# Diagonal score blocks of a causal attention pass packed into full PSUM banks

## The chip, the cores and the metric

One core of one Trainium2 chip runs the whole program. The metric is device time in microseconds, the median of several runs; one more execution was profiled. Engines in the trace: PE is TensorE (PEld its weight loads), ACT ScalarE, DVE VectorE, POOL GpSimd, SP SyncE with the DMA queue.

## What is computed

One transformer layer over 2048 tokens of 256 features: layer norm, causal attention with 16 heads of 16 features in 4 key/value groups (queries and keys normalised, scaled and rotated), and beside it a gated FFN with ternary weights. Both are added to the input. The part that the change touches is the attention:

```python
scores = jnp.einsum('bhtd,bhsd->bhts', q_r, k_r) / math.sqrt(hd)
causal = jnp.tril(jnp.ones((T, T), dtype=bool))
scores = jnp.where(causal[None, None], scores, -jnp.inf)
attn = jax.nn.softmax(scores, axis=-1)
y = jnp.einsum('bhts,bhsd->bhtd', attn, v)
```

Scores are kept transposed, keys on the 128 partitions and queries along the columns. The softmax has no maximum subtracted in the usual case; its sum comes out of the values matmul through a column of ones beside each value column.

## The kernel before

**Tiling.** Queries are cut into four chunks (c = 0 to 3) of 512 (`CH`), keys into blocks of 128 (`BLK`), four to a chunk (`BPC`). A pass (c, i) takes the four heads of key/value group i through all the blocks that chunk c may see: 4(c + 1) steps. There are 16 passes and 160 steps. A step of a block ahead of the chunk is full: 512 query columns for each of the four heads. The last four steps of a pass are the diagonal blocks; block d of them is seen only by the queries from column 128d on, so its steps have 512, 384, 256 and 128 columns (`offset`), and the first 128 of these are the triangle that must be masked.

**A step.** "S" (L1026 to L1037): TensorE computes the scores of two heads into the two banks of a PSUM slot, then those of the other two heads into another slot. ScalarE takes the exp of each slot in one instruction (L528) into a ring of three buffers in SBUF (`probs`, `PRING`). GpSimd zeroes the triangle with one affine_select for each exp of a diagonal step (L457). "V" (L1038 to L1055): TensorE multiplies the values with the probabilities of the four heads (L1053) and adds into the pass's accumulator bank. When a pass is done, VectorE copies the accumulator (L861) and SP's queue moves it into another layout by two DMAs.

**Order.** `attention_plan()` (L44) writes the order out by hand; all engines walk the same list, each doing its own share, so every engine stands in order. V of a step stands two steps behind its S (`LAG`). Beside S and V the list holds: "T", a turn (16 or 8 transposes on TensorE, L965 and L969, and a copy out by VectorE or ScalarE), five of which bring the next chunk's queries and keys into the stacks; in chunks 1 and 2 they stand 10, 8, 6, 4 and 2 steps ahead of the chunk's end (`T_LEFT`); "R", a branch at the head of each chunk that isn't taken here; "O", the output projection of the chunk before (L1000), at position 7, 9 and 7 of chunks 1 to 3 (`O_STEP`); "M" and "W" in the last pass, for the FFN's weights.

**Slots.** Three PSUM slots of two banks go round among all users in the order of the list: every half of an S, each T, O, M and W. A user waits until the one three before it has been read out (`FREED`).

**VectorE's side.** After O it adds the projection into x (L833), then squares(c + 2) and rope_a(c + 2) prepare the queries and keys of the chunk after the next; after the copy of pass (c, 0) comes rope_b (L321 to L327), after that of (c, 1) rope_c (L332 to L670), whose L665 releases the first three turns of chunk c + 1 and whose last line the other two (`stack_ready`). In chunks 2 and 3 it quantises FFN weights between (L682 to L699).

Of the kernel before, what the change touches and what calls it, by code (L numbers as in the profile page):

```python
# [38 lines left out]
NT = len(UNITS)  # L39
TURN_IN_0 = {15: 2}  # L40
PAIRS = NBLK // 2


def attention_plan():  # L44

    steps = [(c, i, sb) for c in range(NCH) for i in range(RATIO) for sb in range(BPC * (c + 1))]
    plan = [("T", 0, k) for k in UNITS] + [("R", 0)]
    last0 = BPC * RATIO - 1
    left_1 = list(UNITS)
    first = {}
    for n, (c, i, sb) in enumerate(steps):
        first.setdefault(c, n)

    assert all(step < BPC * (c + 2) + LAG - 1 for c, step in enumerate(O_STEP))  # L60
    for n, (c, i, sb) in enumerate(steps):
        if n == first[c] and c > 0:
            plan.append(("R", c))
        plan.append(("S", n))
        if n >= LAG and n - LAG not in (last0 - 1, last0):
            plan.append(("V", n - LAG))
        for _ in range(TURN_IN_0.get(n, 0)):
            plan.append(("T", 1, left_1.pop(0)))
        if n == last0:

            plan += [("V", n - 1), ("V", n)] + [("T", 1, k) for k in left_1]
        if 0 < c < NCH - 1:
            left = first[c + 1] - 1 - n
            if left in T_LEFT:
                plan.append(("T", c + 1, UNITS[T_LEFT.index(left)]))
        if c > 0 and n == first[c] + O_STEP[c - 1]:
            plan.append(("O", c - 1))
        if c == NCH - 1 and n == first[c] + 54:
            plan.append(("M", 0))
        if c == NCH - 1 and n in (first[c] + 56, first[c] + 58, first[c] + 60):  # L80
            plan.append(("W", (n - first[c] - 56) // 2))
    for n in range(len(steps) - LAG, len(steps)):
        plan.append(("V", n))
    return steps, plan


def layer_kernel(nc, x_d, wq_d, bq_d, wk_d, bk_d, wv_d, bv_d, wo_d, bo_d, alpha_d, wgu_d, wp_d,
# [14 lines left out]
    with ctx:  # L102
# [152 lines left out]


        users = []
        t_no = o_no = w_no = 0

        BY_ACT = [("T", c, UNITS[j]) for c in (0, 1) for j in (1, 3)]  # L260
        for e in plan:
            if e[0] == "S":
                for p in range(2):
                    users.append((("S", e[1], p), (probs_ready, 2 * e[1] + p + 1)))
            elif e[0] == "T":
# [16 lines left out]
        MASKED = {}  # L282
        for n, (c, i, s) in enumerate(steps):
            if s >= BPC * c:
                MASKED[n] = len(MASKED) * 2 + 2
        LASTV = {}
        for n, (c, i, s) in enumerate(steps):
            LASTV[(c, i)] = n
# [4 lines left out]

        def offset(n):
            c, _, s = steps[n]
            return max(0, (s - BPC * c) * BLK)

# [84 lines left out]
        def _(pool):  # L382
# [66 lines left out]
            pool.wait_ge(xh_ready, PAIRS)  # L449
            for n, (c, i, s) in enumerate(steps):  # L450
# [15 lines left out]
                if s == BPC * c + BPC - 1 and i == (0 if c else RATIO - 1):  # L466
# [18 lines left out]
        def _(act):  # L485
# [31 lines left out]
            for e in plan:  # L517
# [35 lines left out]
        def _(dve):  # L553
# [255 lines left out]
            for e in plan:  # L809
# [94 lines left out]
        def _(pe):  # L904
# [102 lines left out]
            for e in plan:  # L1007
# [8 lines left out]
                elif kind == "R":  # L1016
# [4 lines left out]
                    with nc.tensor.If(big > 0):  # L1021
                        if c:
                            n0 = min(n for n, st in enumerate(steps) if st[0] == c)
                            pe.wait_ge(probs_ready, 2 * n0)
                        row_scores(c)
                elif kind == "S":  # L1026
                    n = e[1]
                    c, i, s = steps[n]
                    off = offset(n)
                    for p in range(2):  # L1030
                        u = ("S", n, p)
                        if FREED[u]:
                            pe.wait_ge(*FREED[u])
                        for j in range(2):
                            rows = slice(64 * j, 64 * j + 64)
                            ins = mm(pair(SLOT[u])[:, j, off:CH], kst[rows, i, BLK * s:BLK * (s + 1)],  # L1036
                                     qst[rows, c % 2, RATIO // 2 * i + p, off:CH], start=True, stop=True)  # L1037
                        ins.then_inc(scores_ready, 1)  # L1038
                elif kind == "V":
                    n = e[1]  # L1040
                    c, i, s = steps[n]
                    off = offset(n)
                    if s == 0:
                        if i == 0:
# [16 lines left out]
                elif kind == "W":  # L1061
# [11 lines left out]
                    ins.then_inc(w_turned, 1)  # L1073
            pe.wait_ge(probs_ready, 2 * NSTEP)
            pe.wait_ge(w_turned_out, 3)
# [85 lines left out]
```

## Time and profile before

| | us |
|---|---|
| median of 3 runs (446.71 to 447.96) | 447.01 |
| the profiled execution | 446.48 |
| its span | 444.6 |
| ACT busy | 334.2 |
| PE busy | 395.0 |
| DVE busy | 279.9 |
| exps (L528), 320 instructions | 256.9 |

The first exp stands at 54.89 us, the last values matmul ends at about 347 us; the FFN stage follows to the end. Busy times are unions of the records of an engine. Records of ScalarE overlap by about a tenth of a microsecond when they follow each other without a pause, and a TensorE record includes the time in which the pipeline drains. A number in square brackets behind a row is the idle time of the engine ahead of it and what ended it.

### The profile page before, as it was taken

How to read it: one execution, taken by the hardware profiler on the slowest of the kernel's cores; microseconds unless marked ns; L12 is line 12 of the kernel's file. 1: busy time of each engine (PE TensorE's matmuls, PEld its weight loads, DVE VectorE, ACT ScalarE, POOL GpSimd, SP SyncE). 2: the span in 40 equal slices, each digit the busy share in tenths (PEclk: the TensorE clock that was granted, in tenths of full speed). 3: DMA queues.
4: the chain of work that ended last, by engine and by line, in shares of the span. 5: the costliest groups of instructions: out<-in, count | busy, mean ns of one | idle time of the engine just before them, and what ended most of it. 6: DMA issues, size and time to landing. Idle time of an engine off the chain costs nothing.

```text
span 444.6 us, 7614 instructions
## 1 busy us (share of the span) xinstructions
PE 395.0 (89%) x2916; PEld 156.4 (35%) x2916; DVE 279.9 (63%) x558; ACT 334.2 (75%) x456; POOL 153.1 (34%) x216
## 2 busy tenths in 40 slices
PE   4799588798889998899988989989899899999995
PEld 3465312332222241122221321211223366566664
DVE  3999685728925419993154589867223585766665
ACT  1165378678988969899969799999998655656561
POOL 4576076960322023402020060110201345555452
PEclk9699769799999999999999999999999999999999
DMA  6500001100100000110000011110000000101011
GB/s 212 114 1 0 2 3 59 38 2 1 47 19 9 26 1 0 49 54 19 25 4 24 25 49 50 46 63 10 25 0 1 26 0 1 48 1 49 1 47 49
DMA packets 15563, 13.37 MB, mean 30 GB/s; under 512 B 6048, under 2 KB 12960, under 8 KB 15520
## 3 DMA queue, kind: packets, MB, share of 16 engines
q1 hardware_dynamic: 14272, 12.20, 8.6%
q10 hardware_dynamic: 1248, 0.59, 0.5%
q8 instruction: 28, 0.46, 0.4%
q14 instruction: 15, 0.12, 0.1%
HBM read 6.50 MB, written 2.10 MB: 19 GB/s over the span
## 4 chain that ended last, share of the span: by engine, by line
PE 39%; ACT 32%; issue 14%; DVE 11%; POOL 2%; DMA 1%; POOLq 0%; DVEq 0%; ACTq 0%
ACT probs L528 31%; PE pp L1099 12%; PE pp L1053 10%; PE pp L1036 5%; PE pp L1115 5%; PE pp L1000 3%; POOL probs L457 1%; DMA x<-in_L_attn_x_dram 1%; DVE stats L576 1%; PE pp L965 1%; ACT stacks L301 1%; PE pp L1082 1%; PE pp L1072 1%; DVE probs L797 1%; PE pp L969 1%
## 5 line engine op out<-in xcount | busy, mean ns | idle before, releaser
L528 ACT ACTIVATE probs<-pp 128x1024 f32<-128x1024 f32 (+3 forms) x320 | 256.9, 968 | 30.4 <-PE pp L1036 30.0
L1053 PE MATMUL pp<-probs,vst 128*32 128x512 f32 (+3 forms) x1280 | 153.0, 550 | 3.2 <-POOL probs L457 2.1
L457 POOL TENSOR_SCALAR_AFFINE_SELECT probs<-probs 128x256 f32<-128x256 f32 x128 | 61.3, 492 | 222.9 <-ACT probs L528 221.1
L1036 PE MATMUL pp<-stacks 64*128 64x512 f16 (+3 forms) x640 | 107.3, 364 | 26.8 <-ACT probs L528 12.7
L1036 PEld LDWEIGHTS pp<-stacks 64*128 64x128 f16 x640 | 26.9, 94 | 163.3 <-ACT probs L528 135.7
L480 POOL TENSOR_TENSOR probs<-probs 128x512 f32<-128x512 f32 x28 | 42.7, 1525 | 35.7 <-ACT probs L549 35.6
L1099 PE MATMUL pp<-xh,qkv 128*128 128x512 f16 x128 | 48.5, 379 | 1.4 <-DVE probs L890 1.4
L1099 PE MATMUL pp<-xl,qkv 128*128 128x512 f16 x128 | 48.5, 379 | 0.0
L540 ACT ACTIVATE probs<-pp 128x512 f32<-128x512 f32 x32 | 19.1, 597 | 30.3 <-PE pp L1099 30.1
L1053 PEld LDWEIGHTS pp<-probs,vst 128*32 128x32 f32 x1280 | 25.7, 108 | 44.0 <-issue 28.6
L890 DVE TENSOR_TENSOR probs<-probs,pp 128x512 f32<-128x512 f32 x32 | 21.9, 685 | 20.3 <-ACT probs L540 17.4
L861 DVE COPY yraw<-pp 128x512 f32<-128x512 f32 x16 | 11.0, 690 | 34.1 <-PE pp L1053 34.1
L1115 PE MATMUL pp<-qkv,stacks 128*128 128x256 bf16 x256 | 32.5, 273 | 0.0
L734 DVE RECIPROCAL yden<-yden 128x512 f32<-128x512 f32 (+1 forms) x9 | 26.9, 2989 | 7.5 <-DMA yden<-yraw 7.5
L1115 PEld LDWEIGHTS pp<-qkv,stacks 128*128 128x128 f16 x256 | 25.1, 98 | 8.6
L920 PE MATMUL pp<-wqkv,xT 128*128 128x384 f32 x64 | 24.8, 520 | 0.2 <-ACT xT L501 0.2
L895 DVE TENSOR_TENSOR stacks<-probs,stacks 128x512 f16<-128x512 f32 x32 | 24.8, 775 | 0.1
L304 DVE COPY stacks<-pp 128x1024 f16<-128x1024 f16 x14 | 9.6, 690 | 23.7 <-PE pp L969 22.6
L546 ACT CAST stacks<-probs 128x512 f16<-128x512 f32 x32 | 19.6, 611 | 3.8 <-DVE probs L890 3.8
L833 DVE TENSOR_TENSOR x<-pp,x 128x1024 f32<-128x1024 f32 x3 | 3.7, 1224 | 26.5 <-PE pp L1000 26.5
L549 ACT ACTIVATE probs<-probs 128x512 f32<-128x512 f32 x32 | 20.2, 630 | 0.0
L506 ACT COPY qkv<-pp 128x384 f32<-128x384 f32 x16 | 7.4, 482 | 14.9 <-PE pp L923 14.9
(147 smaller groups left out, 392.4 us busy)
## 6 DMA issues: line engine op xcount, KB each, us to landing
x<-in_L_attn_x_dram SPq DMA_DIRECT2D x4, 512.0 KB, 9.6
w<-in_L_ffn_w_gate_up_dram SPq DMA_DIRECT2D x8, 256.0 KB, 2.7
ynum<-yraw SPq DMA_DIRECT2D x16, 128.0 KB, 2.7
yden<-yraw SPq DMA_DIRECT2D x16, 128.0 KB, 2.8
out_dram<-x SPq DMA_DIRECT2D x3, 512.0 KB, 3.0
w<-in_L_ffn_w_proj_dram SPq DMA_DIRECT2D x4, 256.0 KB, 3.3
out_dram<-x SPq DMA_DIRECT2D x4, 128.0 KB, 1.8
wqkv<-in_L_attn_Wq_dram ACTq DMA_DIRECT2D x1, 256.0 KB, 8.9
```

The source lines that it names most:

```text
L457: nc.gpsimd.affine_select(out=v, in_=v, compare_op=ALU.is_ge, fill=0.0, base=0, pattern=[[0, 2], [1, BLK]], channel_multiplier=-1).then_in ...
L480: nc.gpsimd.tensor_tensor(ssum[:, c % 2, :], ssum[:, c % 2, :], sq[:, n % 2, :], ALU.add).then_inc(ssum_ready, 1)
L528: nc.scalar.activation(probs_v[:, n % PRING, 2 * p:2 * p + 2, off:CH], pair(SLOT[("S", n, p)])[:, :, off:CH], ACT.Exp, scale=exp_scale).th ...
L549: nc.scalar.activation(sq[:, m % 2, :], hbuf[:, m % 3, :], ACT.Square).then_inc(sq_ready, 1)
L734: link(nc.vector.reciprocal(den, den))
L890: nc.vector.tensor_tensor(hbuf[:, n % 3, :], silu[:, n % 2, :], pp[:, 2 * (n % 2) + 1, :], ALU.mult).then_inc(h_ready, 1)
L895: nc.vector.tensor_tensor(hparts[:, m % HR, 1, :], hbuf[:, m % 3, :], hparts[:, m % HR, 0, :], ALU.subtract).then_inc(lo_ready, 1)
L920: mm(dst, xT[:, a, BLK * b:BLK * (b + 1)], wqkv[:, a, :], start=a == 0, stop=False)
L1036: ins = mm(pair(SLOT[u])[:, j, off:CH], kst[rows, i, BLK * s:BLK * (s + 1)], qst[rows, c % 2, RATIO // 2 * i + p, off:CH], start=True, sto ...
L1053: ins = mm(acc(i)[32 * r:32 * r + 32, off:CH], vst[:, s, i, :], probs_v[:, n % PRING, r, off:CH], start=s == 0, stop=n == LASTV[(c, i)])
L1099: ins = mm(pp[:, 2 * (n % 2) + half, :], wguT[:, a, F * half + 128 * ht:F * half + 128 * (ht + 1)], part[:, a, CH * c:CH * (c + 1)], start ...
L1115: ins = mm(pp[:, 4 + tb, 0:C], hparts[:, n % HR, k, BLK * tb:BLK * (tb + 1)], wpT[:, ht, :], start=ht == 0 and k == 0, stop=ht == NHT - 1 ...
```

## The change

Block d of the diagonal has 512 - 128d columns. The four steps of each pass become three, "a", "b" and "c". "a" is block 0 as before. "b" puts block 1 (384 columns) and block 3 (128) side by side in each bank, which fills it. "c" puts the four heads of block 2 into one slot, two heads of 256 columns in each of its two banks, and so takes one slot and one exp where the others take two. All exps have 1024 columns. GpSimd masks two triangles behind each exp of "b" (two instructions) and four triangles behind the exp of "c" (one instruction). A pass has one step less; the program has 144 steps. The positions in the plan that are counted from the front keep their numbers (`O_STEP`) or are moved to the same full step (M, W), and `T_LEFT` still counts steps from the chunk's end. In chunk 0 two turns stand at step 11, the last, as they stood at step 15.

```diff
-TURN_IN_0 = {15: 2}
+TURN_IN_0 = {11: 2}
...
-    steps = [(c, i, sb) for c in range(NCH) for i in range(RATIO) for sb in range(BPC * (c + 1))]
+    steps = [(c, i, kind) for c in range(NCH) for i in range(RATIO) for kind in list(range(BPC * c)) + ["a", "b", "c"]]
...
-    last0 = BPC * RATIO - 1
+    last0 = 3 * RATIO - 1
...
-        if c == NCH - 1 and n == first[c] + 54:
+        if c == NCH - 1 and n == first[c] + 51:
             plan.append(("M", 0))
-        if c == NCH - 1 and n in (first[c] + 56, first[c] + 58, first[c] + 60):
-            plan.append(("W", (n - first[c] - 56) // 2))
+        if c == NCH - 1 and n in (first[c] + 53, first[c] + 55, first[c] + 57):
+            plan.append(("W", (n - first[c] - 53) // 2))
...
+        UNITS_OF = [1 if st[2] == "c" else 2 for st in steps]
+        UBASE = [sum(UNITS_OF[:n]) for n in range(NSTEP + 1)]
...
         for e in plan:
             if e[0] == "S":
-                for p in range(2):
-                    users.append((("S", e[1], p), (probs_ready, 2 * e[1] + p + 1)))
+                for p in range(UNITS_OF[e[1]]):
+                    users.append((("S", e[1], p), (probs_ready, UBASE[e[1]] + p + 1)))
...
-        for n, (c, i, s) in enumerate(steps):
-            if s >= BPC * c:
-                MASKED[n] = len(MASKED) * 2 + 2
+        masks = 0
+        for n, st in enumerate(steps):
+            if st[2] in ("a", "b", "c"):
+                masks += {"a": 2, "b": 4, "c": 1}[st[2]]
+                MASKED[n] = masks
...
-        def offset(n):
-            c, _, s = steps[n]
-            return max(0, (s - BPC * c) * BLK)
+        def parts_of(n):
+            c, _, kind = steps[n]
+            if kind == "a":
+                return [(BPC * c, 0, 0)]
+            if kind == "b":
+                return [(BPC * c + 1, BLK, 0), (BPC * c + 3, 3 * BLK, 3 * BLK)]
+            if kind == "c":
+                return [(BPC * c + 2, 2 * BLK, 0)]
+            return [(kind, 0, 0)]
...
-            for n, (c, i, s) in enumerate(steps):
+            for n, (c, i, kind) in enumerate(steps):
                 if n in MASKED:
-                    off = offset(n)
-                    for p in range(2):
-                        pool.wait_ge(probs_ready, 2 * n + p + 1)
-                        v = probs_v[:, n % PRING, 2 * p:2 * p + 2, off:off + BLK]
-                        nc.gpsimd.affine_select(out=v, in_=v, compare_op=ALU.is_ge, fill=0.0, base=0,
-                                                pattern=[[0, 2], [1, BLK]], channel_multiplier=-1).then_inc(masked, 1)
-                if n == BPC * RATIO - 1:
+                    for p in range(UNITS_OF[n]):
+                        pool.wait_ge(probs_ready, UBASE[n] + p + 1)
+                        v = probs_v[:, n % PRING, 2 * p:2 * p + 2, :]
+                        if kind == "a":
+                            diagonals = [v[:, :, 0:BLK]]
+                        elif kind == "b":
+                            diagonals = [v[:, :, 0:BLK], v[:, :, 3 * BLK:CH]]
+                        else:
+                            diagonals = [v.rearrange("p h (b t) -> p (h b) t", t=2 * BLK)[:, :, 0:BLK]]
+                        for d in diagonals:
+                            nc.gpsimd.affine_select(out=d, in_=d, compare_op=ALU.is_ge, fill=0.0, base=0,
+                                                    pattern=[[0, d.shape[1]], [1, BLK]],
+                                                    channel_multiplier=-1).then_inc(masked, 1)
+                if n == 3 * RATIO - 1:
...
-                    off = offset(n)
                     if n >= PRING:
                         act.wait_ge(values_done, n - PRING + 1)
-                    for p in range(2):
-                        act.wait_ge(scores_ready, 2 * n + p + 1)
-                        nc.scalar.activation(probs_v[:, n % PRING, 2 * p:2 * p + 2, off:CH],
-                                             pair(SLOT[("S", n, p)])[:, :, off:CH], ACT.Exp,
+                    for p in range(UNITS_OF[n]):
+                        act.wait_ge(scores_ready, UBASE[n] + p + 1)
+                        nc.scalar.activation(probs_v[:, n % PRING, 2 * p:2 * p + 2, :],
+                                             pair(SLOT[("S", n, p)])[:, :, :], ACT.Exp,
                                              scale=exp_scale).then_inc(probs_ready, 1)
...
                 elif kind == "S":
                     n = e[1]
-                    c, i, s = steps[n]
-                    off = offset(n)
+                    c, i, kind = steps[n]
                     for p in range(2):
-                        u = ("S", n, p)
-                        if FREED[u]:
+                        u = ("S", n, min(p, UNITS_OF[n] - 1))
+                        if p < UNITS_OF[n] and FREED[u]:
                             pe.wait_ge(*FREED[u])
-                        for j in range(2):
-                            rows = slice(64 * j, 64 * j + 64)
-                            ins = mm(pair(SLOT[u])[:, j, off:CH], kst[rows, i, BLK * s:BLK * (s + 1)],
-                                     qst[rows, c % 2, RATIO // 2 * i + p, off:CH], start=True, stop=True)
-                        ins.then_inc(scores_ready, 1)
+                        for s, q0, col in parts_of(n):
+                            if kind == "c":
+                                col = 2 * BLK * p
+                            for j in range(2):
+                                rows = slice(64 * j, 64 * j + 64)
+                                ins = mm(pair(SLOT[u])[:, j, col:col + CH - q0], kst[rows, i, BLK * s:BLK * (s + 1)],
+                                         qst[rows, c % 2, RATIO // 2 * i + p, q0:CH], start=True, stop=True)
+                        if p >= 2 - UNITS_OF[n]:
+                            ins.then_inc(scores_ready, 1)
...
                     if n in MASKED:
                         pe.wait_ge(masked, MASKED[n])
                     else:
-                        pe.wait_ge(probs_ready, 2 * n + 2)
-                    for r in range(RATIO):
-                        ins = mm(acc(i)[32 * r:32 * r + 32, off:CH], vst[:, s, i, :], probs_v[:, n % PRING, r, off:CH],
-                                 start=s == 0, stop=n == LASTV[(c, i)])
+                        pe.wait_ge(probs_ready, UBASE[n + 1])
+                    for s, q0, col in parts_of(n):
+                        for r in range(RATIO):
+                            bank = r
+                            if kind == "c":
+                                bank, col = r % 2, 2 * BLK * (r // 2)
+                            ins = mm(acc(i)[32 * r:32 * r + 32, q0:CH], vst[:, s, i, :],
+                                     probs_v[:, n % PRING, bank, col:col + CH - q0],
+                                     start=s == 0, stop=n == LASTV[(c, i)])
                     ins.then_inc(values_done, 1)
...
```

## Rows read from the trace of the kernel before

**Rows 1.** The page of the kernel before: engines' busy times, and the chain that ended last.

```profile
PE 395.0 (89%) x2916; PEld 156.4 (35%) x2916; DVE 279.9 (63%) x558; ACT 334.2 (75%) x456; POOL 153.1 (34%) x216
...
ACT probs L528 31%; PE pp L1099 12%; PE pp L1053 10%; PE pp L1036 5%; PE pp L1115 5%; PE pp L1000 3%; POOL probs L457 1%; DMA x<-in_L_attn_x_dram 1%; DVE stats L576 1%; PE pp L965 1%; ACT stacks L301 1%; PE pp L1082 1%; PE pp L1072 1%; DVE probs L797 1%; PE pp L969 1%
```

**Rows 2.** Stretches: from:to and length, busy times, granted clock, DMA share, GB/s.

```profile
54.89:62.26 7.37, 6.27 (x34) 0.98 (x30) 6.94 (x17) 4.98 (x8) 5.20 (x8) 0.50 0.01 3
54.89:84.93 30.04, 24.61 (x242) 7.95 (x240) 21.11 (x34) 22.65 (x34) 22.96 (x38) 0.84 0.10 37
84.93:122.09 37.16, 33.56 (x246) 9.30 (x246) 26.45 (x40) 31.91 (x41) 16.36 (x20) 0.92 0.04 15
122.09:145.79 23.70, 21.18 (x204) 6.61 (x196) 9.10 (x10) 19.69 (x27) 6.40 (x16) 1.00 0.04 14
145.79:167.57 21.78, 20.49 (x150) 6.56 (x148) 7.48 (x6) 17.92 (x22) 3.44 (x6) 1.00 0.04 14
167.57:208.47 40.90, 36.49 (x290) 7.98 (x288) 34.20 (x74) 39.24 (x48) 11.94 (x20) 1.00 0.10 33
...
232.36:262.64 30.28, 28.37 (x210) 8.25 (x208) 16.94 (x30) 27.01 (x33) 3.49 (x7) 1.00 0.08 27
262.64:290.05 27.41, 25.12 (x194) 5.42 (x192) 23.24 (x53) 26.91 (x33) 6.25 (x11) 1.00 0.16 49
...
101.53:121.89 20.36, 17.77 (x152) 4.18 (x152) 19.50 (x35) 19.36 (x24) 4.58 (x8) 1.00 0.07 27
```

**Rows 3.** Timeline of ACT: start, length, operation; in brackets the idle time before it.

```profile
68.09 4.90 ACT L528 ACTIVATE probs<-pp 128x1024 f32<-128x1024 f32 x8 [0.51 <-PE pp L1036]
...
77.75 0.66 ACT L528 ACTIVATE probs<-pp 128x256 f32<-128x256 f32 x2
...
84.93 5.61 ACT L528 ACTIVATE probs<-pp 128x1024 f32<-128x1024 f32 x6 [1.32 <-PE pp L1036]
...
290.05 1.02 ACT L528 ACTIVATE probs<-pp 128x1024 f32<-128x1024 f32 x1 [0.50 <-PE pp L1036]
```

**Rows 4.** Timeline of PE at the end of pass (3,1).

```profile
287.55 1.07 PE L1053 MATMUL pp<-probs,vst 128*32 128x512 f32 x8
...
288.76 0.85 PE L1053 MATMUL pp<-probs,vst 128*32 128x384 f32 x8
289.55 0.61 PE L1036 MATMUL pp<-stacks 64*128 64x512 f16 x4
```

**Rows 5.** Timeline, all engines, from the projection O(0) to the first turn of chunk 2.

```profile
97.70 3.72 PE L1000 MATMUL pp<-wo,ynum 128*128 128x256 f32 x16
...
101.53 1.23 DVE L833 TENSOR_TENSOR x<-pp,x 128x1024 f32<-128x1024 f32 x1 [9.74 <-PE pp L1000]
...
101.85 1.94 ACT L528 ACTIVATE probs<-pp 128x1024 f32<-128x1024 f32 x2 [4.15 <-PE pp L1036]
...
121.47 0.42 DVE L665 COPY qs<-qs 128x768 f16<-128x768 f16 x1
...
124.52 0.62 PE L969 MATMUL pp<-identh,qs 128*128 128x128 f16 x8
```

**Rows 6.** The page's group of selects, and timelines of POOL and DVE in (2,1).

```profile
L457 POOL TENSOR_SCALAR_AFFINE_SELECT probs<-probs 128x256 f32<-128x256 f32 x128 | 61.3, 492 | 222.9 <-ACT probs L528 221.1
...
185.65 2.92 POOL L457 TENSOR_SCALAR_AFFINE_SELECT probs<-probs 128x256 f32<-128x256 f32 x2 [0.30 <-ACT probs L528]
...
186.73 1.57 DVE L327 TENSOR_TENSOR ra<-ra,rb 128x1280 f32<-128x1280 f32 x1
```

**Rows 7.** Timeline of PE behind the branch ahead of chunk 3.

```profile
231.86 0.60 PE L1036 MATMUL pp<-stacks 64*128 64x512 f16 x4 [1.80 <-issue]
...
233.75 0.43 PE L1053 MATMUL pp<-probs,vst 128*32 128x128 f32 x8
```

**Rows 8.** Timeline of PE at the end of the attention stage.

```profile
341.48 1.07 PE L1072 MATMUL pp<-identb,wq 128*128 128x128 bf16 x16
...
347.24 0.39 PE L1099 MATMUL pp<-xh,qkv 128*128 128x512 f16 x1
```

More of the change, by code:

```diff
@@ L39 @@
 NT = len(UNITS)
-TURN_IN_0 = {15: 2}
+TURN_IN_0 = {11: 2}
 PAIRS = NBLK // 2
 def attention_plan():
-    steps = [(c, i, sb) for c in range(NCH) for i in range(RATIO) for sb in range(BPC * (c + 1))]
+    steps = [(c, i, kind) for c in range(NCH) for i in range(RATIO) for kind in list(range(BPC * c)) + ["a", "b", "c"]]
     plan = [("T", 0, k) for k in UNITS] + [("R", 0)]
-    last0 = BPC * RATIO - 1
+    last0 = 3 * RATIO - 1
     left_1 = list(UNITS)
     first = {}
-    for n, (c, i, sb) in enumerate(steps):
+    for n, (c, i, kind) in enumerate(steps):
         first.setdefault(c, n)
-    assert all(step < BPC * (c + 2) + LAG - 1 for c, step in enumerate(O_STEP))
-    for n, (c, i, sb) in enumerate(steps):
+    assert all(step < BPC * (c + 1) + 3 + LAG - 1 for c, step in enumerate(O_STEP))
+    for n, (c, i, kind) in enumerate(steps):
         if n == first[c] and c > 0:
@@ L282, in layer_kernel @@
         MASKED = {}
-        for n, (c, i, s) in enumerate(steps):
-            if s >= BPC * c:
-                MASKED[n] = len(MASKED) * 2 + 2
+        masks = 0
[3 more added lines that the diff above has]
+                MASKED[n] = masks
         LASTV = {}
-        for n, (c, i, s) in enumerate(steps):
+        for n, (c, i, kind) in enumerate(steps):
             LASTV[(c, i)] = n
@@ L449, in _ @@
             pool.wait_ge(xh_ready, PAIRS)
-            for n, (c, i, s) in enumerate(steps):
+            for n, (c, i, kind) in enumerate(steps):
                 if n in MASKED:
-                    off = offset(n)
-                    for p in range(2):
-                        pool.wait_ge(probs_ready, 2 * n + p + 1)
-                        v = probs_v[:, n % PRING, 2 * p:2 * p + 2, off:off + BLK]
-                        nc.gpsimd.affine_select(out=v, in_=v, compare_op=ALU.is_ge, fill=0.0, base=0,
-                                                pattern=[[0, 2], [1, BLK]], channel_multiplier=-1).then_inc(masked, 1)
-                if n == BPC * RATIO - 1:
+                    for p in range(UNITS_OF[n]):
[12 more added lines that the diff above has]
+                if n == 3 * RATIO - 1:
                     for k in range(1, NCH):
@@ L465, in _ @@
                                                 ALU.subtract).then_inc(xl_ready, 1)
-                if s == BPC * c + BPC - 1 and i == (0 if c else RATIO - 1):
+                if kind == "c" and i == (0 if c else RATIO - 1):
                     nc.gpsimd.tensor_tensor(x[:, BPC * c:BPC * (c + 1), :], x[:, BPC * c:BPC * (c + 1), :],
@@ L1023, in _ @@
                             n0 = min(n for n, st in enumerate(steps) if st[0] == c)
-                            pe.wait_ge(probs_ready, 2 * n0)
+                            pe.wait_ge(probs_ready, UBASE[n0])
                         row_scores(c)
@@ L1027, in _ @@
                     n = e[1]
-                    c, i, s = steps[n]
-                    off = offset(n)
+                    c, i, kind = steps[n]
                     for p in range(2):
-                        u = ("S", n, p)
-                        if FREED[u]:
+                        u = ("S", n, min(p, UNITS_OF[n] - 1))
+                        if p < UNITS_OF[n] and FREED[u]:
                             pe.wait_ge(*FREED[u])
-                        for j in range(2):
-                            rows = slice(64 * j, 64 * j + 64)
-                            ins = mm(pair(SLOT[u])[:, j, off:CH], kst[rows, i, BLK * s:BLK * (s + 1)],
-                                     qst[rows, c % 2, RATIO // 2 * i + p, off:CH], start=True, stop=True)
-                        ins.then_inc(scores_ready, 1)
+                        for s, q0, col in parts_of(n):
[7 more added lines that the diff above has]
+                            ins.then_inc(scores_ready, 1)
                 elif kind == "V":
                     n = e[1]
-                    c, i, s = steps[n]
-                    off = offset(n)
-                    if s == 0:
+                    c, i, kind = steps[n]
+                    if kind == (0 if c else "a"):
                         if i == 0:
@@ L1073, in _ @@
                     ins.then_inc(w_turned, 1)
-            pe.wait_ge(probs_ready, 2 * NSTEP)
+            pe.wait_ge(probs_ready, UBASE[NSTEP])
             pe.wait_ge(w_turned_out, 3)
```

## The prediction

> **What bounds the kernel now.** I read the page first: ScalarE (ACT) is busy 334.2 us and TensorE (PE) 395.0 us of 444.6, but the chain that ended last runs through the exps of L528 for 31% of the span [rows 1]. The change touches only the attention stage, 54.89 to 347.24 us, so I cut the table of stretches at the first exp of the passes (c, i) [rows 2]. In the pass (3,1), 27.41 us long, ACT is busy 26.91; in (3,0), 27.01 of 30.28. The stage is bound by ACT, with PE close behind.
>
> The pace of ACT comes from its timeline. Six exps of 1024 columns run from 84.93 for 5.61 us; records overlap by about 0.10 (one is 1.02 long), so one costs (5.61 - 0.10)/6 = 0.918 us. Two exps of 256 columns take 0.66, so (0.66 - 0.10)/2 = 0.28 each. The line through both is 0.067 us fixed and 0.00083 us per column. A group's eight diagonal exps take 4.90 - 0.10 = 4.80 us without a pause [rows 3]. A full step is two exps, 1.84 us.
>
> Behind the diagonal ACT stands idle. At (3,1) to (3,2) it pauses 0.50 us [rows 3], and the PE rows say why: the last small steps give PE a values step of 1.0 us (L1053, 512 columns), small scores, a values step of 0.79 (288.76 to 289.55) and only then the scores of the next full step [rows 4]. ACT needs just 0.56 us for the two exps of 256, so it runs out of filled slots. PE is the late one there, though it has slack over the whole pass.
>
> **The sum, part by part.** Let a, b, c be the three new steps; T is the end of b's second exp.
>
> *Exps.* Eight become five: 5 x 0.918 = 4.59 us against 4.80, 0.21 saved per group, 3.4 us in 16 groups, if ACT is what limits. The three removed instructions at 0.067 us give the same 0.20. The Trainium skill ("ScalarE: Activation LUTs", What ACT_TABLE_LOAD costs) has 186 ns plus 0.833 ns a column, with 93 ns of overlap between neighbours; by it 48 exps fewer would give 48 x 0.093 = 4.5 us, an estimate that I don't use.
>
> *Matmuls.* The same matmuls with the same widths are issued, in another order: a values step of b is 384 and 128 columns. I price it at 1.13 us, between 0.79 (384 alone [rows 4]) and 1.22 (the isolated 0.43 at 233.75 [rows 7] added), and its scores at 0.35 behind each exp. c has 0.35 of scores and 0.57 of values.
>
> *The pause of 0.50.* At T the scores of c and of the next pass's first unit are in PSUM already. PE then fills the second unit (T + 0.35) and runs b's values: these wait for two selects behind b's second exp, T + 0.06 + 2 x 0.41 = T + 0.93 at the usual 0.41, so they last to T + 2.05. The next scores are in by T + 2.4; ACT has c and two more exps up to T + 2.75. So the pause goes, with 0.35 us of slack. c's select has twice the elements: between 0.41 and 0.82 us, I take 0.8. It ends at T + 1.8, and PE doesn't want it before T + 2.4. Next late is ACT itself.
>
> So an undisturbed pass takes (2 full steps' exps + 5) x 0.918. **(3,1) and (3,2):** 29 exps, 26.6 us against 27.41 [rows 2], 0.8 each; **(3,0)** has the same tail (its pause by the output projection stays): 0.9. Sum 2.5 us.
>
> **(3,3)** gives nothing: M and W stand beside the same full steps as before, and its end is PE: from the last transposes at 341.48 to the first FFN matmul at 347.24 it has no gap [rows 8], and it has the same work after. 0 us.
>
> **Chunk 0,** 30.04 us [rows 2]. In the first 7.37 us the granted clock is 0.50, the level of 1.2 GHz [rows 2]. Walking the order with PE's times doubled until 63.5, an estimate, puts the first exp of (0,2) at 66.45 instead of 68.09: PE binds, and what goes is the wait of small steps for their selects. Then two passes at 4.59 us end the exps at 75.6 instead of 78.41. The hand-over (turns, ACT's copy, the branch: 78.41 to 84.93, 6.5 us [rows 3]) stays, and POOL's block behind the last select moves with it. 2.9 us saved, if the low clock lasts no longer.
>
> **Chunk 1** is where I expect the gain to be lost. The projection O(0) stays at position 7, which is now the first step of (1,1) and no longer the last of (1,0). PE reaches it when b's values are done: its end moves from 16.5 us after the chunk's start (97.70 + 3.72 - 84.93) to 17.2. DVE takes up the projection and then works without a pause until the first turn's operands are ready: 101.42 to 121.89 us, 20.5 us [rows 5], busy 19.5 of the last 20.4 [rows 2]. That chain doesn't shrink. But the first turn of chunk 2 moves ahead: ten steps before the end is now the fourth step of (1,2), and it would be wanted some 34 us after the start; it can start only at 17.2 + 20.5 = 37.7. PE stands in order, so the scores of a, S(c), all values and the later turns queue behind this wait, and ACT runs dry about 3.5 us. Before, the turn came at 124.52, 2.6 us after its operands: nobody waited. Plus 0.55 for the turn [rows 5] and 0.4 for scores, a's first exp comes at 38.6 instead of 37.16 [rows 2]: a loss of 1.4 us, though ACT's pause of 4.15 beside O(0) shrinks to 3.3 (it holds full exps while PE projects). From there 20 exps (18.4 us) and five turns, for which ACT waits 0.2 to 0.6 each time, and PE's stop at the branch: 21.1 us against 23.70 [rows 2]. Net 1.2 us saved.
>
> **Chunk 2.** (2,0): O(1) now lies beside exps of 1024 columns; from the second step, 14 x 0.918 to a, 1.25 to the last values, 3.72 projection, 1.75 until the next pass: 20.5 against 21.78 [rows 2], 1.3 saved. (2,1) and (2,2): 42 exps, 38.5 us, against 40.90. Here selects are held by DVE: while L327 runs (186.73, 1.57 us) two selects take 2.92 us instead of 0.82 [rows 6]. The same DVE chain now meets b's second exp: one long hold puts b's values 1.3 us late, less 0.35 of slack: 1.0 lost (both held: 2.6). 1.4 saved. (2,3): the turns cost as before, the 1.80 us in which PE waits for nothing that shows, behind the branch [rows 7], stays but meets an exp of 0.918 where it met one of 0.28: 0.9 saved.
>
> Sum: 2.9 + 1.2 + 1.3 + 1.4 + 0.9 + 2.5 = 10.2 us. The profiled execution took 446.48 us (span 444.6 and 1.9 around it), 0.5 under the median of 447.01. From the median: **436.8 us**. The FFN stage behind 347 us is untouched. SP's queue issues the same transfers in the same order.
>
> **Rivals.** *A, no wait in chunk 1.* If DVE's chain behind O(0) is shorter than I read, the turn isn't late. Then 3.5 us come back, less 0.4 for the turn's own cost: 433.7 us. Against it: the chain is all but without idle time. *B, the turns and projections take it all.* PE is busy 21.18 of 23.70 us in the stretch with turns [rows 2]; if PE binds there, (1,x), (2,0) and (2,3) give nothing: 10.2 - 3.4 = 6.8, 440.2 us. *C, only the fixed cost of exps is saved* (the pauses move and stay): 3.4 us, 443.6. That is also the case in which the packing doesn't do what it is said to for PE. Against it: 0.50 of pause is tied to exps of 256 columns, which no longer exist. *D, slower: the selects.* b's values wait for two selects behind one exp, and each can be held by a DVE operation. If both are held as in [rows 6], V(b) is 2.92 - 0.82 = 2.1 us late, 1.8 beyond the slack, in each of the 11 groups that I count as free: +19.7 us, 456.5. It decides from an average lateness of 0.35 + 10.2/11 = 1.3 us a group. Against it: the mean select takes 0.49 us [rows 6]. For D also speaks a rule of the Trainium skill ("Perfetto Trace Analysis", Optimizing Scalar/DVE Operations): where ScalarE causes bubbles on others, breaking instructions up lets work finish sooner, and here they are merged. The Trainium skill's "SBUF — State Buffer" (SBUF: two separate sides) has VectorE and GpSimd take one port pair in turn, the loser blocked for the whole instruction; the held selects agree.
>
> **How the numbers follow.** Forecast 0.52 (435 to 438.5); A 0.13, B 0.15, C 0.10, D 0.06, within a microsecond of before for causes not named 0.04. What a measurement of this kernel tells from no change is about 0.3%, 1.3 us. Faster: 0.52 + 0.13 + 0.15 + 0.10 = 0.90; same 0.04; slower 0.06. The range holds forecast, A and B with the unknown select lengths around them, 433.0 to 443.0; C, D and the unnamed, 0.20, stay out.
>
> **What would show it.** 48 exps fewer: 272 in all, every one 128x1024. (3,1) at 26.6 us with no pause before (3,2). In chunk 1 PE waiting some 3 us for DVE L665 (or L670) at the first turn, ACT dry with it. c's select near 0.8. A long hold of a select in (2,1). The prediction is wrong if the pause at group ends stays 0.5, if the first turn doesn't wait, or if PE's low clock in chunk 0 lasts longer.

## The result, and the profile after

The changed kernel takes 442.41 us (median of 4 runs, 441.88 to 443.78) against 447.18 (median of 4). The ratio is 0.9894, with a 95% interval of 0.9873 to 0.9916: about 4.7 us faster, clear of noise, and less than half of the 10.2 us of the forecast. The profiled execution took 441.88 us, 4.60 less than the one of before; its span is 440.0.

The page's groups of the exps, the values, the selects and the scores (columns as before: busy, mean ns of one, idle time ahead and its releaser):

```profile
L548 ACT ACTIVATE probs<-pp 128x1024 f32<-128x1024 f32 x272 | 253.0, 1142 | 30.5 <-PE pp L1058 30.0
L1079 PE MATMUL pp<-probs,vst 128*32 128x512 f32 (+3 forms) x1280 | 152.8, 560 | 10.6 <-POOL probs L477 9.4
L477 POOL TENSOR_SCALAR_AFFINE_SELECT probs<-probs 128x256 f32<-128x256 f32 (+1 forms) x112 | 60.1, 556 | 219.3 <-ACT probs L548 218.5
L1058 PE MATMUL pp<-stacks 64*128 64x512 f16 (+3 forms) x640 | 101.3, 366 | 17.8 <-ACT probs L548 5.1
```

The exps are 272, all of 1024 columns. Their busy time fell by 3.9 us (253.0 against 256.9). But ScalarE's idle time behind PE is 30.0 us as before, and PE now waits 9.4 us for selects ahead of the values where it waited 2.1:

```profile
PE pp L1053 <- POOL probs L457: 2.1, 5, 0.8
```

(That is a row of the kernel before: us in total, times, longest.) The mean select takes 556 ns, not 492 [rows 6]; 16 of the 112 have twice the elements. Cut at the same places as [rows 2]:

```profile
54.07:82.66 28.59, 23.25 (x244) 8.36 (x240) 21.28 (x34) 21.81 (x23) 22.72 (x34) 0.82 0.11 39
82.66:122.29 39.63, 32.76 (x250) 9.45 (x246) 27.67 (x42) 31.72 (x34) 16.62 (x18) 0.91 0.04 15
122.29:144.86 22.57, 21.27 (x198) 6.54 (x196) 8.25 (x8) 19.18 (x20) 5.96 (x14) 0.92 0.04 14
144.86:165.56 20.70, 19.75 (x142) 6.42 (x140) 6.38 (x5) 17.63 (x20) 2.57 (x7) 1.00 0.04 14
165.56:207.32 41.76, 36.73 (x290) 8.21 (x288) 34.48 (x75) 38.36 (x42) 11.74 (x15) 0.96 0.10 32
207.32:229.87 22.55, 20.25 (x192) 6.43 (x192) 8.64 (x8) 20.12 (x22) 3.87 (x9) 1.00 0.04 13
229.87:259.18 29.31, 27.83 (x210) 8.23 (x208) 16.02 (x28) 26.54 (x30) 2.42 (x5) 1.00 0.09 28
259.18:286.01 26.83, 24.49 (x192) 5.30 (x192) 23.92 (x54) 26.58 (x31) 6.74 (x10) 1.00 0.16 50
286.01:312.49 26.48, 24.54 (x194) 5.38 (x192) 16.08 (x39) 26.48 (x31) 2.88 (x8) 1.00 0.09 30
312.49:342.64 30.15, 28.02 (x265) 8.54 (x263) 9.30 (x11) 28.85 (x32) 4.00 (x10) 1.00 0.03 10
```

| stretch | before | forecast | after |
|---|---|---|---|
| chunk 0 | 30.04 | 27.1 | 28.59 |
| chunk 1 to a of (1,2) | 37.16 | 38.6 | 39.63 |
| on to the second step of (2,0) | 23.70 | 21.1 | 22.57 |
| on to (2,1) | 21.78 | 20.5 | 20.70 |
| (2,1) and (2,2) | 40.90 | 39.5 | 41.76 |
| (2,3) | 23.89 | 23.0 | 22.55 |
| (3,0), (3,1), (3,2) | 85.09 | 82.6 | 82.62 |
| (3,3) to the FFN | 29.79 | 29.8 | 30.15 |
| sum | 292.35 | 282.2 | 288.57 |

The stage gives 3.8 us. The other 0.8 of the profiled difference lie ahead of it (the first exp stands at 54.07 instead of 54.89), where nothing was changed; the FFN is 97.4 us long in both. Chunk 3's first three passes came out as forecast. What is missing is in chunk 0, chunk 1 and (2,1) with (2,2).

The worst place, timelines of DVE, POOL and PE:

```profile
183.51 1.58 DVE L339 TENSOR_TENSOR ra<-ra,cost 128x1280 f32<-128x1280 f32 x1
185.12 1.57 DVE L341 TENSOR_TENSOR ra<-ra,rb 128x1280 f32<-128x1280 f32 x1
...
183.15 4.94 POOL L477 TENSOR_SCALAR_AFFINE_SELECT probs<-probs 128x256 f32<-128x256 f32 x5 [0.41 <-ACT probs L548]
...
187.56 1.94 PE L1079 MATMUL pp<-probs,vst 128*32 128x384 f32 x16 [3.01 <-POOL probs L477]
189.43 1.03 PE L1058 MATMUL pp<-stacks 64*128 64x512 f16 x4
```

b's four selects and c's one take 4.94 us beside two long DVE operations: b's second select takes 1.65 us beside L339, its third 1.65 beside L341. PE stands still for 3.01 us, and then its values step takes 1.94 us instead of 1.0. The granted clock of the stretches goes with it (PEclk is the third number from the end):

```profile
184.50:187.50 3.00, 0.05 (x2) 0.00 (x0) 2.90 (x4) 2.25 (x3) 3.00 (x4) 0.98 0.00 0
187.50:190.40 2.90, 2.84 (x22) 0.75 (x22) 2.66 (x9) 0.26 (x1) 0.59 (x2) 0.50 0.32 90
```

The turn of chunk 2 waits as forecast:

```profile
120.68 0.42 DVE L685 COPY qs<-qs 128x768 f16<-128x768 f16 x1
...
121.25 0.61 PE L989 MATMUL pp<-identh,qs 128*128 128x128 f16 x8 [2.91 <-DVE qs L685]
...
122.29 1.94 ACT L548 ACTIVATE probs<-pp 128x1024 f32<-128x1024 f32 x2 [2.64 <-PE pp L1058]
```

Four more waits for selects at the end of passes, and the last one ahead of the FFN:

```profile
60.35 1.94 PE L1079 MATMUL pp<-probs,vst 128*32 128x384 f32 x16 [0.80 <-POOL probs L477]
...
72.34 1.07 PE L1079 MATMUL pp<-probs,vst 128*32 128x384 f32 x16 [1.97 <-POOL probs L477]
...
112.55 1.07 PE L1079 MATMUL pp<-probs,vst 128*32 128x384 f32 x16 [1.39 <-POOL probs L477]
...
260.02 1.07 PE L1079 MATMUL pp<-probs,vst 128*32 128x384 f32 x16 [0.95 <-POOL probs L477]
...
341.20 1.50 PE L1079 MATMUL pp<-probs,vst 128*32 128x384 f32 x24 [0.40 <-POOL probs L477]
```

### The profile page after: what moved, and what is told of

Read it like the earlier page. It is cut to its first block, busy times and chain, and to the rows that moved or that the text cites. A ratio compares the mean times of both kernels' runs of the same rounds, so it can differ in the third digit from the quotient of the medians.

```text
span 440.0 us, 7534 instructions
## 1 busy us (share of the span) xinstructions
PE 388.7 (88%) x2916; PEld 155.7 (35%) x2916; DVE 279.3 (63%) x558; ACT 330.3 (75%) x408; POOL 152.0 (35%) x200
## 4 chain that ended last, share of the span: by engine, by line
PE 39%; ACT 28%; DVE 15%; issue 11%; POOL 4%; DMA 1%; POOLq 0%; DVEq 0%; ACTq 0%
ACT probs L548 27%; PE pp L1126 12%; PE pp L1079 10%; PE pp L1058 6%; PE pp L1142 5%; POOL probs L477 3%; PE pp L1020 3%; DMA x<-in_L_attn_x_dram 1%; DVE stats L596 1%; DVE rb L335 1%; PE pp L989 1%; PE pp L985 1%; ACT stacks L315 1%; PE pp L1109 1%; DVE ra L339 1%
## 5 line engine op out<-in xcount | busy, mean ns | idle before, releaser
L548 ACT ACTIVATE probs<-pp 128x1024 f32<-128x1024 f32 x272 | 253.0, 1142 | 30.5 <-PE pp L1058 30.0
L477 POOL TENSOR_SCALAR_AFFINE_SELECT probs<-probs 128x256 f32<-128x256 f32 (+1 forms) x112 | 60.1, 556 | 219.3 <-ACT probs L548 218.5
L1058 PE MATMUL pp<-stacks 64*128 64x512 f16 (+3 forms) x640 | 101.3, 366 | 17.8 <-ACT probs L548 5.1
L1058 PEld LDWEIGHTS pp<-stacks 64*128 64x128 f16 x640 | 25.4, 95 | 139.5 <-ACT probs L548 112.1
L1079 PEld LDWEIGHTS pp<-probs,vst 128*32 128x32 f32 x1280 | 27.8, 111 | 60.1 <-issue 40.6
L940 PE MATMUL pp<-wqkv,xT 128*128 128x384 f32 x64 | 23.4, 497 | 0.0
L569 ACT ACTIVATE probs<-probs 128x512 f32<-128x512 f32 x32 | 20.2, 630 | 0.0
L1126 PEld LDWEIGHTS pp<-xh,qkv 128*128 128x128 bf16 x128 | 12.7, 99 | 14.3 <-DVE probs L910 1.9
```

The source lines that it names most:

```text
L477: nc.gpsimd.affine_select(out=d, in_=d, compare_op=ALU.is_ge, fill=0.0, base=0, pattern=[[0, d.shape[1]], [1, BLK]], channel_multiplier=-1 ...
L569: nc.scalar.activation(sq[:, m % 2, :], hbuf[:, m % 3, :], ACT.Square).then_inc(sq_ready, 1)
L940: mm(dst, xT[:, a, BLK * b:BLK * (b + 1)], wqkv[:, a, :], start=a == 0, stop=False)
L1058: ins = mm(pair(SLOT[u])[:, j, col:col + CH - q0], kst[rows, i, BLK * s:BLK * (s + 1)], qst[rows, c % 2, RATIO // 2 * i + p, q0:CH], start ...
L1079: ins = mm(acc(i)[32 * r:32 * r + 32, q0:CH], vst[:, s, i, :], probs_v[:, n % PRING, bank, col:col + CH - q0], start=s == 0, stop=n == LAS ...
L1126: ins = mm(pp[:, 2 * (n % 2) + half, :], wguT[:, a, F * half + 128 * ht:F * half + 128 * (ht + 1)], part[:, a, CH * c:CH * (c + 1)], start ...
```

## The experiments

**Theory M:** the missing gain went into selects that DVE operations hold up. **Theory C:** it went into the turn that waits in chunk 1. All times below are set against the kernel before on the same chip; a microsecond is the ratio times 447.2, and the changed kernel stands at 0.9894 [0.9873, 0.9916].

**e1, the changed kernel without selects.**

```diff
-                if n in MASKED:
+                if n in ():
...
-                    if n in MASKED:
+                    if n in ():
                         pe.wait_ge(masked, MASKED[n])
```

GpSimd's two blocks of other work now wait for the same exps in place of the selects.

> The changed kernel without GpSimd's selects: the values steps of the diagonal wait for the exps alone. It leaves out the causal mask inside the diagonal blocks, nothing else. Theory M (selects held up by DVE operations are what the missing gain went into, in (0,0), (0,2), (1,1), (2,1)): the PE waits of 0.8, 2.0, 1.4 and 3.0 us for L477 vanish, and of these about 5 us come off the time: some 437 us, the forecast sum. (2,1) to (2,2) then runs without a pause of ScalarE. Rival C (the turn that waits for its operands in chunk 1 is the main loss): under 2 us come off, 440.5 us or more, and the pause of 2.64 us ahead of a of (1,2) gets longer, to about 3.5, as the pass ahead of it ends sooner.

Measured 432.5 us, ratio 0.9679 [0.9651, 0.9707], 9.6 us below the changed kernel: about twice the 5 us that M asked for. From the first exp of (2,1) on, its ScalarE timeline shows 56 exps without a pause:

```profile
161.22 51.83 ACT L550 ACTIVATE probs<-pp 128x1024 f32<-128x1024 f32 x56 [0.29 <-PE pp L1060]
```

The turn's pause is 3.18 us there, the 3.5 that C gave for earlier passes; so C's loss exists too, and M's is the larger.

**e2, the same in the kernel before** (the same edits).

> The kernel before without its selects (it leaves out the causal mask inside the diagonal blocks). It tells what the selects cost in the old order. Theory M (the change doubled the selects behind one exp and so made them dearer): the old kernel gains only 1 to 2 us here (it waited 12.3 us of PE for selects in all, but most beside idle PE), so 445.5, and the packing is worth 8 to 10 us without masks against 4.8 with them. Rival: the selects cost both kernels the same, the gain of the packing stays near 5 us without them.

Measured 444.4 us, ratio 0.9947 [0.9927, 0.9967]. The selects cost the old order 2.4 us and the new one 9.6. Without them the packing is worth 0.9679 / 0.9947 = 0.9731, 12.0 us. That is more than the 8 to 10 us expected. The forecast had 10.2 with 1.0 charged for selects, so 11.2 without, which is near it. The rival (same cost in both) falls.

The same cuts in the profiled executions of all four kernels say where:

| stretch | before | e2 | after | e1 |
|---|---|---|---|---|
| chunk 0 | 30.04 | 29.63 | 28.59 | 25.64 |
| chunk 1 to a of (1,2) | 37.16 | 36.90 | 39.63 | 37.97 |
| on to the second step of (2,0) | 23.70 | 24.21 | 22.57 | 22.07 |
| on to (2,1) | 21.78 | 21.78 | 20.70 | 20.70 |
| (2,1) and (2,2) | 40.90 | 40.14 | 41.76 | 38.13 |
| (2,3) | 23.89 | 24.04 | 22.55 | 22.66 |
| (3,0), (3,1), (3,2) | 85.09 | 85.09 | 82.62 | 82.26 |
| (3,3) to the FFN | 29.79 | 29.47 | 30.15 | 29.55 |
| sum | 292.35 | 291.26 | 288.57 | 278.98 |

In (2,1) and (2,2) the selects cost the new order 3.6 us and the old one 0.8, beside the same DVE operations. In chunk 0 they cost 3.0 and 0.4. Not all of e1's 9.6 us are waits for selects; a part is the granted clock (last section). e1 also takes out the time that a select needs when nothing holds it, and doesn't tell it from the holds; only e4 does that, at one place.

**e3, the turns of chunk 1 later.**

```diff
+            turns = [8, 6, 4, 2, 1] if c == 1 else T_LEFT
-            if left in T_LEFT:
+            if left in turns:
```

> The changed kernel with the five turns of chunk 1 at 8, 6, 4, 2 and 1 steps ahead of the chunk's end instead of 10, 8, 6, 4 and 2; chunk 2 as it is. The first turn then stands behind b's scores in (1,2) and meets operands that are ready. Theory C (the wait of 2.91 us of PE for DVE L685 is a real loss): that wait falls under 0.5 us, the pause of ScalarE of 2.64 us goes, and with the turns closer together 1.5 to 2.5 us come off: 440 to 441 us. Rival (the turns need the same PE time and only push the pause further down the chunk): 442.4 give or take 0.5.

Measured 438.18 us, ratio 0.9817 [0.9781, 0.9853], 3.4 us below the changed kernel, where 1.5 to 2.5 were expected. PE has no wait for the turn's operands any more, and ScalarE runs through (1,2) from its second step:

```profile
113.64 12.21 ACT L549 ACTIVATE probs<-pp 128x1024 f32<-128x1024 f32 x13 [0.70 <-PE pp L1059]
```

More came off than the pause of 2.64 us. In the profiled executions the stretch that the edit touches, from the first exp of (1,2) to the second step of (2,0), is 30.66 us long instead of 33.58: 2.9 us. There the low clock behind the stop (0.74 and 0.61 granted in the 5.3 us after it) is gone too. Another 1.1 us came off in (1,0), 12.37 us for 13.47, ahead of anything that the edit moves; the last section says what differed there.

**e4, rope_b(3) behind the quantised piece.**

```diff
-                        if 0 < c < NCH - 1 and i == 0:
+                        if c == 1 and i == 0:
                             rope_b(c + 1)
...
                             pieces(c, i + 1)
+                        if c == 2 and i == 0:
+                            rope_b(c + 1)
```

> The changed kernel with one DVE order changed: in chunk 2 the rotation rope_b(3) stands behind the quantised piece instead of ahead of it, so that its two long operations (L339, L341, 1.58 and 1.57 us) no longer stand where b of (2,1) is masked. Nothing is left out. Theory M: the five selects that took 4.94 us take about 2.5, the PE wait of 3.01 us falls under 1, ScalarE's pause of 3.40 us at the second step of (2,2) falls to under 1, and about 2.5 to 3 us come off: 439.5 us. Rival (GpSimd was late for another reason): no change, 442.4.

Measured 439.32 us, ratio 0.9837 [0.9809, 0.9865], 2.5 us less. The pause of 3.40 us is gone and the wait for b's selects is 0.78; c's and the last of b's are still held by shorter DVE work:

```profile
184.54 2.25 POOL L477 TENSOR_SCALAR_AFFINE_SELECT probs<-probs 128x256 f32<-128x256 f32 x3 [0.15 <-ACT probs L548]
...
185.81 1.07 PE L1081 MATMUL pp<-probs,vst 128*32 128x384 f32 x16 [0.78 <-POOL probs L477]
...
166.04 40.63 ACT L548 ACTIVATE probs<-pp 128x1024 f32<-128x1024 f32 x44 [0.29 <-PE pp L1060]
```

Only the order of two DVE blocks was changed, so it was these two operations that held GpSimd. The PE step behind the shorter wait takes 1.07 us: the clock stayed high. (2,1) and (2,2) take 38.45 us there, for 41.76 in the changed kernel and 38.13 in e1.

**e5, block 2 in two slots.**

```diff
-        UNITS_OF = [1 if st[2] == "c" else 2 for st in steps]
+        UNITS_OF = [2 for st in steps]
...
+                        w = 2 * BLK if steps[n][2] == "c" else CH
```

> One part of the change alone: blocks 1 and 3 share full banks as in the changed kernel, but block 2 keeps two slots and two exps of 512 columns (six exps in a group). Packing c costs ScalarE nothing by the line 0.067 + 0.00083 us a column but one fixed part: 16 x 0.067 = 1.1 us. Theory 1 (what hides the values wait is the length of c's exp, the same 0.9 to 1.0 us in both forms): 443.5 us, within 1.5 of the changed kernel. Rival (an odd number of slots in a group shifts the round of slots so that the next pass is filled earlier; without it the 0.50 us pauses come back): 449 us, as 15 transitions x 0.45.

Measured 444.05 us, ratio 0.9927 [0.9894, 0.9959]: 1.5 us above the changed kernel by the middle, not told apart from it by the intervals. Its seven times run from 440.68 to 444.81 us, and the trace is of the lowest. The rival's 449 is out. In (3,1) to (3,2) no pause shows; one run of 17 exps passes through the end of the pass:

```profile
277.39 15.07 ACT L549 ACTIVATE probs<-pp 128x1024 f32<-128x1024 f32 x17
```

So what removes the 0.50 us of [rows 3] is that the 128-column step is gone (block 3 beside block 1), not the odd number of slots.

**e6, e3 and e4 together.**

> Both single edits of before together: the turns of chunk 1 later, and rope_b(3) behind the quantised piece. Nothing is left out. If the two losses are independent, the gains of 4.2 and 3.1 us add: 435.1 us. If they overlap (one wait hiding the other) it stays above 437.

Measured 435.16 us, ratio 0.9757 [0.9724, 0.9791], 6.1 us below the changed kernel; 3.4 + 2.5 = 5.9. The two losses are independent and add.

**e7, values three steps behind.**

```diff
-LAG = 2
+LAG = 3
...
-PRING = 3
+PRING = 4
...
-            plan += [("V", n - 1), ("V", n)] + [("T", 1, k) for k in left_1]
+            plan += [("V", n - 2), ("V", n - 1), ("V", n)] + [("T", 1, k) for k in left_1]
```

> The changed kernel with the values three steps behind their scores and four probability buffers in place of two and three (the three bf16 tiles of the quantiser move into the memory of the QKV weights, which are read out by then, to make room). Nothing is left out. Theory M: every values step gets 1.8 us more behind its selects, which covers the waits of 0.8, 2.0, 1.4 us and most of 3.0; the wait of the first turn in chunk 1 stays. Between e1's 432.5 and the changed kernel's 442.4, nearer to e1: 434 to 436. Rival (ScalarE and TensorE are both full, the later values only move the waits, and the accumulators and projections come later): 441 or more.

Measured 436.83 us, ratio 0.9788 [0.9756, 0.9821], 4.7 us less; 434 to 436 was expected. PE's waits for selects fall from 17.3 (weight loads) and 9.4 us to 5.5 and 1.3; in (2,1) the stop is 1.29 us and the pause 0.49. The turn now waits longer, since PE comes to it sooner, and takes 4.07 us of ScalarE:

```profile
185.99 1.07 PE L1078 MATMUL pp<-probs,vst 128*32 128x384 f32 x16 [1.29 <-POOL probs L476]
...
187.49 29.06 ACT L547 ACTIVATE probs<-pp 128x1024 f32<-128x1024 f32 x31 [0.49 <-PE pp L1057]
...
120.24 1.94 ACT L547 ACTIVATE probs<-pp 128x1024 f32<-128x1024 f32 x2 [4.07 <-PE pp L1057]
```

**e8, e7 with e3's turns.**

> Three steps behind and the turns of chunk 1 later (8, 6, 4, 2, 1 steps ahead of its end). If both theories hold it has neither the selects' waits nor the turn's: 4 us under e7, 430 to 432 us. If the turn's wait only bites because PE comes to it early behind few values, it takes under 2 us off e7.

Measured 433.49 us, ratio 0.9717 [0.9685, 0.9749]: 3.2 us under e7, and its median 1.5 us above the upper end of the 430 to 432 that was expected.

**e9, e8 with e4's order.**

> All three: values three steps behind with four buffers, the turns of chunk 1 later, rope_b(3) behind the quantised piece. Nothing is left out. With three steps of lag the long hold in (2,1), 3 us, was covered but for about 1.2 us; taking it out as well should give 1 us more than 433.5: 432 to 433. Rival: nothing left of it, 433.5.

Measured 432.15 us, ratio 0.9685 [0.9659, 0.9712], 14.1 us below the kernel before: the best version, and level with e1, which has no selects at all. Its interval overlaps that of e8, so the last 1.4 us rest on the medians.

**e10, the projection one position earlier** (`O_STEP = [6, 9, 7]` in the changed kernel).

> The changed kernel with the projection O(0) at position 6 of chunk 1 (behind a's values of (1,0)) in place of 7 (behind b's). Theory C says that DVE's chain of about 20 us, which begins at the end of O(0), sets the first turn: O(0) ends 1.0 to 1.5 us earlier, the turn's operands come earlier by the same, the PE wait for L685 falls from 2.91 to about 1.5 and 1 us comes off: 441.4 us. Against it: ScalarE has only c's exp and less filled while PE projects, so its pause beside O(0) may grow from 3.26 to 4.2 us and eat it all: 442.4.

Measured 439.83 us, ratio 0.9866 [0.9842, 0.9890]; 1.3 us less by the middle, intervals overlap. The wait at the turn was expected to fall to about 1.5 us. The trace is plainer than the time: the wait is 2.11 us instead of 2.91, ScalarE's pause at the turn 1.83 instead of 2.64, and beside O(0) 3.57 instead of 3.26.

```profile
95.93 3.72 PE L1020 MATMUL pp<-wo,ynum 128*128 128x256 f32 x16
...
120.41 0.61 PE L989 MATMUL pp<-identh,qs 128*128 128x128 f16 x8 [2.11 <-DVE qs L685]
```

**e11, e9 with the earlier projection.**

> e9 with O(0) at position 6. As the turns don't wait any more, an earlier projection has nothing to give: the same as e9 within 1 us, or slower by up to 1 us for the longer pause beside O(0).

Measured 433.01 us, ratio 0.9725 [0.9689, 0.9761]: 0.9 us above e9 by the medians and 1.8 by the ratios, with intervals that meet. An earlier projection has nothing to give here, as expected.

## Why the prediction was wrong

The direction was right, the mechanism of the gain was right, and one cost was sized at a fraction of what it is.

- **Pace of the exps and the pause at group ends: right.** b's values take 1.0 us (1.13 priced), c's select 0.64 (between 0.41 and 0.82). (3,0) to (3,2) give 2.5 us as forecast, and the pause of 0.50 is gone; what is left is one of 0.25 at 261.52, behind a wait of 0.95 for a select. e1 against e2 puts the packing at 12.0 us without selects, for 11.2 in the sum. One sum is slightly off: two selects of 0.41 end at T + 0.88 and not at T + 0.93, so the slack is 0.40 by the prediction's own prices.
- **Held selects: the step that failed.** The prediction had them at one place, (2,1), and took "one long hold", 1.0 us, out of a range that went to 2.6. Two of b's selects were held there, one after the other: 3.01 us of PE, 3.40 of ScalarE, and the stretch is 2.3 us longer than forecast. [rows 6] had both holds already: the first of the two selects that take 2.92 us starts at 185.65, while another DVE operation runs, and only the second stands beside L327:

```profile
185.05 1.65 DVE L325 TENSOR_TENSOR ra<-ra,cost 128x1280 f32<-128x1280 f32 x1
```

The prediction read them as one. And they were left out at (0,0), (0,2) and (1,1): 0.80, 1.97 and 1.39 us of PE. I had set chunk 0 down to the clock, and even counted the small steps' wait for their selects as a gain. In chunk 1 the hold in (1,1) came out as a pause of 0.69 ahead of the turn's, and the turn's was shorter for it. e1 and e2: the selects cost the new order 9.6 us and the old 2.4, so 7.2 of the packing's 12.0 go back. The likely reason is in the order: before, a held select belonged to a step with one select behind each exp, and the values steps that followed were small; now two queue behind each exp of b and a slack of 0.35 us is all there is. Rival D named this mechanism; it happened at length in 4 groups of 16 and for under 1 us in three more ((2,2) 0.33, (3,0) 0.95, (3,3) 0.40), so it took back part of the gain and not all of it. The sentence of the Trainium skill that D cites ("Perfetto Trace Analysis", Optimizing Scalar/DVE Operations) is said of a ScalarE or VectorE that isn't saturated, and as something that may help. ScalarE is busy 26.91 of 27.41 us in (3,1), and what hurt here was not a longer exp but the selects behind it.
- **The turn in chunk 1: right in kind and nearly in size.** 2.91 us of PE, 2.64 of ScalarE (3.5 forecast, less the earlier pause of 0.69). e3, e8 and e10 show it. DVE's chain from the projection's end (97.18 + 3.72 = 100.90) to 121.10 is 20.2 us for 20.5. Rival A is out.
- **What follows a stop: missing from the sum.** Behind the turn's wait and behind the one in (2,1) the granted clock is at its lower level for part of the next microseconds. The stretch behind a of (1,2) is 1.5 us longer than forecast.
- **The low clock at the chunks' beginnings: later, not longer.** In chunk 0 it lasts as long as before (50.9 to 64.5 us, before 50.2 to 63.8), but ends 10.4 us behind the first exp and not 8.9: PE is slow for 1.5 us more of the chunk. The prediction had named that as a sign of being wrong. The pass (0,1) takes 6.91 us at a granted clock of 0.62, and 5.62 at 1.00 in the trace of e6, which has the same selects; so a part of what e1 gains in chunk 0 is the clock's too, which ends 7.7 us behind the first exp there. In chunk 1 it was there ahead of the first exp (84.93) and now comes 2.3 us behind it (82.66), so that it covers more of (1,0); ScalarE pauses 0.90 us ahead of a of (1,0), where it was 0.42. No select is held in (1,0). This pass gives about the 1.0 us by which the stretch up to a of (1,2) exceeds the forecast:

```profile
80.00:84.20 4.20, 2.16 (x44) 1.79 (x32) 3.29 (x4) 2.39 (x2) 4.20 (x3) 1.00 0.17 62
84.40:91.00 6.60, 5.66 (x24) 0.80 (x20) 6.53 (x4) 5.64 (x7) 6.60 (x3) 0.50 0.02 5
```

(before), and after:

```profile
80.00:84.90 4.90, 1.63 (x14) 0.41 (x10) 4.66 (x3) 3.87 (x4) 4.90 (x4) 1.00 0.16 57
85.10:91.70 6.60, 6.13 (x26) 0.78 (x26) 5.00 (x3) 5.28 (x7) 4.49 (x2) 0.50 0.01 4
```

- **The end of (3,3): slightly wrong.** "It has the same work after" left out that PE waits for c's select: 0.40 us.
- **The projections:** 20.70 for 20.5 in (2,0), pause 3.26 for 3.3 in (1,1). Right. (2,3) gave 1.3 us for 0.9.

## What to carry to other kernels

Fewer and fuller instructions on the busiest engine pay through the waits that they remove and not through their own fixed cost (here 3.4 us by the sum, of 12.0). Count what they do to the slack of the step behind them: each long DVE operation that may stand beside the helper engine's work has to be held against that slack at every place where it can fall, not only where the old trace shows a hold. And a position that is counted from the end of a loop moves ahead in time when the loop gets shorter, towards operands that don't.

## What the runs showed of the hardware that I had not expected

A PE stop of about 3 us can bring TensorE's clock down behind it: in (2,1) the granted clock is 0.98 in the 3.00 us in which PE has 0.05 us of work and 0.50, the level of 1.2 GHz, in the 2.90 us of full work that follow, with values steps at 1.94 us instead of 1.07. Behind the stop of 0.78 us in e4 and that of 1.29 us in e7 the same step took 1.07. But it doesn't always happen: e10, which moves only a projection of chunk 1, has the same stop at the same place, 3.02 us, and its clock stays at 1.00:

```profile
185.97 1.07 PE L1079 MATMUL pp<-probs,vst 128*32 128x384 f32 x16 [3.02 <-POOL probs L477]
...
182.95:185.95 3.00, 0.00 (x1) 0.00 (x0) 2.90 (x4) 2.20 (x3) 3.00 (x4) 1.00 0.00 0
185.97:188.87 2.90, 2.82 (x33) 0.88 (x33) 2.66 (x9) 1.40 (x2) 0.53 (x1) 1.00 0.43 90
```

The pair gives the price: (2,1) and (2,2) take 41.76 us in the changed kernel and 40.69 in e10, so 1.1 us went to the clock and the rest to the wait. What decides whether it falls is open. The same goes for (1,0): it takes 13.47 us in the changed kernel, whose low clock ends 9.2 us behind the chunk's first exp, and 12.37 both in e1, without selects, and in e3, with all of them, where it ends 6.0 and 6.1 us behind it. So 1.1 of the 1.7 us that e1 gains ahead of a of (1,2) are no wait for a select, and single differences of a microsecond between profiled executions can be the clock's.

GpSimd's selects end a fixed time, 0.26 to 0.27 us, behind the DVE operation that holds them (L670 to 111.51, select to 111.77; L341 to 186.70, select to 186.96). Two selects of the changed kernel in (0,2) take 1.93 us together; the first (1.39 us, to 71.75) ends only when L348, with two SBUF inputs, is through at 71.48:

```profile
70.18 1.30 DVE L348 TENSOR_TENSOR qs<-ra,qs 128x1024 f16<-128x1024 f32 x1
...
70.36 1.93 POOL L477 TENSOR_SCALAR_AFFINE_SELECT probs<-probs 128x256 f32<-128x256 f32 x2
```

The Trainium skill ("GPSIMD Engine Reference", Specifications) says that GpSimd's SBUF interfaces are shared with VectorE, with contention for DVE instructions in a 2-port mode or with two SBUF inputs. The trace agrees: L339, L341 and L348 have two SBUF inputs, and moving the first two (e4) removed their hold. The cast L346 from fp32 to fp16 held a select too, with one input: it runs from 69.05 to 69.73 us, and a select that starts at 69.07 ends at 69.99, again 0.26 behind. It takes 0.68 us for 1024 elements where L348 takes 1.30; no row shows its mode.
